# One block for three stages of an attention layer, an earlier lead, and the output weights' low halves on GpSimd

**Profile.** The page is one execution under the profiler, slowest core; times in us unless marked ns, Lnnn a source line. Parts: engine busy times, 40 slices in busy tenths (PEclk is TensorE's granted clock), DMA queues, the critical chain, the costliest instruction groups (busy, mean ns, idle before and its releaser), DMA issues. The chain is left out here.

```text
span 2323.3 us, 49625 instructions
## 1 busy us (share of the span) xinstructions
PE 2235.4 (96%) x18768; PEld 1629.6 (70%) x18768; DVE 1817.7 (78%) x2806; ACT 1543.6 (66%) x2751; POOL 1189.8 (51%) x1070
## 2 busy tenths in 40 slices
PE   8999999996999999999999999999999999988995
PEld 6888878873666666666666666666666676776774
DVE  4454434564999999999999999999999999756776
ACT  4333223424888888888888888888888888853231
POOL 1000001113777777777777777777777777841000
PEclk9999999997999999999999999999999999999997
DMA  7554336452222222221223222222122222255330
GB/s 258 156 184 153 121 104 187 151 112 90 45 45 59 62 58 46 53 67 49 55 45 75 45 59 45 74 47 59 45 72 49 59 45 44 54 158 158 92 97 29
DMA packets 330748, 197.87 MB, mean 85 GB/s; under 512 B 180580, under 2 KB 293380, under 8 KB 330532
## 3 DMA queue, kind: packets, MB, share of 16 engines
q1 hardware_dynamic: 320004, 157.59, 26.0%
q0 software_dynamic: 10528, 37.37, 5.7%
HBM read 128.68 MB, written 66.22 MB: 84 GB/s over the span
## 5 line engine op out<-in xcount | busy, mean ns | idle before, releaser
L951 POOL TENSOR_TENSOR probs_t<-probs,probs_t 128x512 f16<-128x512 f32 (+1 forms) x960 | 1105.5, 1159 | 423.2 <-ACT probs_t L1077 404.6
L1068 ACT ACTIVATE probs<-scores_below,score_scales 128x512 f32<-128x512 f32 (+1 forms) x960 | 686.3, 715 | 215.3 <-DVE scores_below L1135 208.3
L1022 PE MATMUL scores_t<-queries_pair,keys_pair 128*128 128x512 f16 (+1 forms) x2880 | 783.7, 382 | 27.7 <-PEq L264 14.1
L1040 PE MATMUL out_acc<-values_hi,probs_t 128*128 128x129 f16 (+1 forms) x7680 | 808.1, 220 | 1.2 <-POOL probs_t L951 1.2
L1040 PEld LDWEIGHTS out_acc<-values_hi,probs_t 128*128 128x128 f16 (+1 forms) x7680 | 623.9, 97 | 112.6 <-POOL probs_t L951 1.5
L1040 PE MATMUL out_acc<-values_lo,probs_t 128*128 128x128 f16 (+1 forms) x3840 | 701.5, 218 | 0.0
L1135 DVE TENSOR_TENSOR scores_below<-scores_t,row_shifts_all 128x512 f32<-128x512 f32 (+1 forms) x960 | 644.4, 675 | 57.5 <-PE scores_t L1022 57.3
L1077 ACT ACTIVATE probs_t<-probs 128x512 f16<-128x512 f32 (+1 forms) x960 | 588.9, 614 | 0.0
L190 DVE TENSOR_REDUCE piece_mins<-lead_scores 128x1 f32<-128x1024 f32 x488 | 543.7, 1114 | 32.6 <-PE lead_scores L182 28.0
L1040 PEld LDWEIGHTS out_acc<-values_lo,probs_t 128*128 128x128 f16 (+1 forms) x3840 | 377.4, 98 | 111.7 <-issue 0.4
L1022 PEld LDWEIGHTS scores_t<-queries_pair,keys_pair 128*128 128x128 f16 (+1 forms) x2880 | 258.0, 99 | 265.9 <-DVE scores_below L1135 47.4
(11 more groups left out here) (181 smaller groups left out, 1978.8 us busy)
## 6 DMA issues: line engine op xcount, KB each, us to landing
queries_scratch<-q_rows SPq DMA_DIRECT2D x32, 512.0 KB, 3.0
queries_pair<-queries_scratch SPq DMA_DIRECT2D x128, 128.0 KB, 4.4
row_shifts_all<-row_shift_scratch SPq DMA_DIRECT2D x64, 256.0 KB, 4.5
heads_scratch<-out_rows_turned SPq DMA_DIRECT2D x256, 64.0 KB, 3.8
raw_area<-heads_scratch SPq DMA_DIRECT2D x64, 256.0 KB, 2.7
fresh_area<-keys_scratch SPq DMA_DIRECT2D x16, 929.0 KB, 7.1
values_scratch<-kv_slots SPq DMA_DIRECT2D x56, 256.0 KB
fresh_area<-values_scratch SPq DMA_DIRECT2D x16, 896.0 KB
```

The source lines that it names most:

```text
L951: nc.gpsimd.tensor_tensor(pt[0:n, g % 2, c, LO, :], pe_[0:n, m % ERING, :], pt[0:n, g % 2, c, HI, :], ALU.subtract).then_inc(lo_done, 1)
L1022: last = nc.tensor.matmul(sc[0:n, m % SRING, :], ks[:, j % 2, a, c * P:c * P + n], sh.queries_of(g)[:, b, :], start=k == 0, stop=k == 2)
L1040: last = nc.tensor.matmul(oacc[:, n % 2, 0:cols], pt[0:r, g % 2, c, p, u * P:(u + 1) * P], rhs[0:r, j % 2, c, 0:cols], start=c == 0 and te ...
L1068: nc.scalar.activation(pe_[0:n, m % ERING, :], dt[0:n, m % DRING, :], ACT.Exp, scale=sh.score_scale[0:n, B + b:B + b + 1]).then_inc(e_done, 1)
```

**Timings so far.**

| | us |
|---|---|
| median of 3 runs | 2320.02 |
| lowest and highest | 2319.81 and 2324.64 |
| the profiled execution's own time | 2325.28 |
| its span in the profile | 2323.3 |
| TensorE busy (matmuls) | 2235.4 (96%) |
| VectorE busy | 1817.7 (78%) |
| ScalarE busy | 1543.6 (66%) |
| GpSimd busy | 1189.8 (51%) |

**Task.**

```python
def _L0_xattn_ref(latents, context, Wq, Wk, Wv, Wo):     # 4 x 256 latents, 4 x 1601 context rows, 512 wide
    hidden_states = jnp.concatenate([context, latents], axis=1)
    q = (latents @ Wq).reshape(b, q_len, 4, 8, 128)      # 32 heads, 4 of keys and values
    k = (hidden_states @ Wk).reshape(b, kv_len, 4, 128)
    v = (hidden_states @ Wv).reshape(b, kv_len, 4, 128)
    scores = jnp.einsum('bqhgd,bkhd->bhgqk', q, k) * scale
    attn = jax.nn.softmax(scores.astype(jnp.float32), axis=-1)
    out = jnp.einsum('bhgqk,bkhd->bqhgd', attn, v).reshape(b, q_len, 4096)
    return out @ Wo
...
x = x + _L0_xattn_ref(_layernorm(x), ctx_4096, Wq, Wk, Wv, Wo)
x = x + _L0_ffn_ref(_layernorm(x), ...)                  # quantized gate, up (512 to 256) and down (256 to 512)
return x
```

**Modification.**

- The three stages no longer open a block each: each returns five programs, and one block runs them one after the other on every engine. Nothing makes the engines meet between two stages except the kernel's own semaphores.
- The leads of the first three groups stand one query head earlier, so the last head has none.
- SyncE's order: queries of four groups, not three, are loaded in `project`; the second keys are loaded in `project` once the first are split; the row shifts of groups 0 and 1 are spread in `project` one head after their last lead, and those of group 2 at the start of `attend`.
- In `output`, the low halves of the 16 later weights are subtracted by GpSimd, not VectorE. GpSimd issues the first four loads, the six row loads and the making of the identity, and then for each weight subtracts and issues the load four further on.

```diff
-FIRST_LOADS = 2 + UPFRONT
+FIRST_LOADS = 2 + QRING
...
-        LEADS_AT = HEADS - UPFRONT * UNITS
+        LEADS_AT = HEADS - 1 - UPFRONT * UNITS
...
-            return h - LEADS_AT if h >= LEADS_AT else None
+            return h - LEADS_AT if 0 <= h - LEADS_AT < UPFRONT * UNITS else None
...
-        block = stack.enter_context(nc.Block())
-
-        @block.gpsimd
-        def _(pool):
+        def pool_program(pool):
...
             for par in range(2):
-                sp.wait_ge(q_st[par], 16 * (UPFRONT + 1))
+                sp.wait_ge(q_st[par], 16 * (QRING + 1))
...
             for t in range(5, HEADS // 2):
                 store_queries(t)
-                g = (unit(2 * t + 1) or 0) // UNITS
-                if unit(2 * t + 1) == UNITS * g + UNITS - 1:
-                    spread_of(sp, sh, r_scr, g)
...
+                if t == (KEYS_AT + KSTEPS) // 2:
+                    sp.wait_ge(sh.k_lo, KSTEPS)
+                    sp.dma_start(sh.kraw, k_scr[0, 1]).then_inc(sh.k_ld, 16)
+                for g in range(LEAD):
+                    if 2 * t + 1 == LEADS_AT + UNITS * (g + 1):
+                        spread_of(sp, sh, r_scr, g)
...
-            for h in range(LEADS_AT, HEADS):
+            for h in range(LEADS_AT // 2 * 2, HEADS):
                 pe.wait_ge(wq_lo, h + 3)
                 for half in range(2):
                     q_half(h // 2, h % 2, half)
-                    lead_piece(nc, pe, sh, sa, unit(h), half)
+                    if unit(h) is not None:
+                        lead_piece(nc, pe, sh, sa, unit(h), half)
+        return pool_program, sp_program, act_program, dve_program, pe_program
...
-            load_k(1)
+            spread_of(sp, sh, r_scr, LEAD)
             for par in range(2):
                 sp.wait_ge(sh.q_st[par], 16 * (HEADS // 2 + 1))
-            load_q(3)
...
-            for n in range(FIRST_WO, W_PIECES):
-
-                if n >= FIRST_WO + 4:
-                    pool.wait_ge(w_lo, n - 3)
-                if n == FIRST_WO + 4:
-                    make_ident()
+            def load_weights(n):
...
+            pool.wait_ge(sh.pv_done, ALL)
+            for n in range(FIRST_WO, FIRST_WO + 4):
+                load_weights(n)
             for dst, src in ((ginv[:, 0], inv_g), (ginv[:, 1], inv_u), (iinv, inv_i), (gscale[:, 0], s_wg), (gscale[:, 1], s_wu), (dscale, s_wd)):
                 pool.dma_start(dst, src.partition_broadcast(P)).then_inc(rows_ld, 16)
+            make_ident()
+            for n in range(FIRST_WO, W_PIECES):
+                pool.wait_ge(w_hi, n + 1)
+                nc.gpsimd.tensor_tensor(flat(w_split(n, LO)), flat(w_raw(n)), flat(w_split(n, HI)).bitcast(F32), ALU.subtract).then_inc(w_lo, 1)
+                if n + 4 < W_PIECES:
+                    pool.wait_ge(w_lo, n + 1)
+                    load_weights(n + 4)
...
-                    for n in weights_at(b, r):
-                        dve.wait_ge(w_hi, n + 1)
-                        nc.vector.tensor_tensor(flat(w_split(n, LO)), flat(w_raw(n)), flat(w_split(n, HI)).bitcast(F32), ALU.subtract).then_inc(w_lo, 1)
...
+        with nc.Block() as block:
+            @block.gpsimd
+            def _(pool):
+                for programs in stages:
+                    programs[0](pool)
...
```

More of the change, by code:

```diff
@@ L89, in __init__ @@
         self.q_ld = [sem(f"q_loaded{p}") for p in range(QRING)]
+        self.k_ld = sem("k_loaded")
         self.k_first, self.v_ld = sem("first_k_loaded"), sem("v_loaded")
@@ L414, in _, with sp_program @@
                     load_wq(t, par)
-        @block.sync
-        def _(sp):
+        def sp_program(sp):
             def load_wk(g):
@@ L490, in _, with act_program @@
                 store_queries(t)
-                g = (unit(2 * t + 1) or 0) // UNITS
-                if unit(2 * t + 1) == UNITS * g + UNITS - 1:
-                    spread_of(sp, sh, r_scr, g)
-        @block.scalar
-        def _(act):
+                if t == (KEYS_AT + KSTEPS) // 2:
[4 more added lines that the diff above has]
+                        spread_of(sp, sh, r_scr, g)
+        def act_program(act):
             act.sem_inc(h_hi, H_B)
@@ L602, in _, with dve_program @@
                     values_hi(nc, sh, 0, v_part(h))
-        @block.vector
-        def _(dve):
+        def dve_program(dve):
             dve.sem_inc(h_lo, H_B)
@@ L780, in _, with pe_program @@
                         shifts_of(nc, dve, sh, unit(h) // UNITS)
-        @block.tensor
-        def _(pe):
+        def pe_program(pe):
             pe.sem_inc(xt_done, KC)
@@ L892, in attend @@
         oacc = stack.enter_context(nc.psum_tensor("out_acc", [P, 2, 512], F32))
-        k_ld, v_ld = sem("k_loaded"), sh.v_ld
+        k_ld, v_ld = sh.k_ld, sh.v_ld
         q_ld = sh.q_ld
@@ L1296, in make_ident @@
                                         pattern=[[-1, P]], channel_multiplier=1).then_inc(id_made, 1)
-            pool.wait_ge(sh.pv_done, ALL)
-            for n in range(FIRST_WO, W_PIECES):
-                if n >= FIRST_WO + 4:
-                    pool.wait_ge(w_lo, n - 3)
-                if n == FIRST_WO + 4:
-                    make_ident()
+            def load_weights(n):
                 if n < PIECES:
@@ L1657, in cross_attention_ffn, with _ @@
         sh = Shared(nc, stack, sem)
-        project(nc, sem, sh, x, ctx_t, wq, wk, wv, k_scr, v_scr, q_scr, r_scr, m_scr, w_scr)
+        stages = [project(nc, sem, sh, x, ctx_t, wq, wk, wv, k_scr, v_scr, q_scr, r_scr, m_scr, w_scr)]
         entry = Entry(nc, stack)
-        attend(nc, sem, sh, entry, wo, k_scr, v_scr, q_scr, o_scr, r_scr)
-        output(nc, sem, sh, entry, x, wo, wgt, wut, wdt, (inv_g, inv_u, inv_i, s_wg, s_wu, s_wd), o_scr, out)
+        stages.append(attend(nc, sem, sh, entry, wo, k_scr, v_scr, q_scr, o_scr, r_scr))
+        stages.append(output(nc, sem, sh, entry, x, wo, wgt, wut, wdt, (inv_g, inv_u, inv_i, s_wg, s_wu, s_wd), o_scr, out))
+        with nc.Block() as block:
[3 more added lines that the diff above has]
+                    programs[0](pool)
+            @block.sync
+            def _(sp):
+                for programs in stages:
+                    programs[1](sp)
+            @block.scalar
+            def _(act):
+                for programs in stages:
+                    programs[2](act)
+            @block.vector
+            def _(dve):
+                for programs in stages:
+                    programs[3](dve)
+            @block.tensor
+            def _(pe):
+                for programs in stages:
+                    programs[4](pe)
 _INS = ["x", "ctx_4096", "L0_xattn_Wq", "L0_xattn_Wk", "L0_xattn_Wv", "L0_xattn_Wo", "L0_ffn_w_gate", "L0_ffn_w_up", "L0_ffn_w_down",
```

**Outcome.** New time over old: 0.9962, so close to no change.

The changed kernel takes 2312.53 us (median; 2309.92 to 2314.90) against 2320.02 us: 0.9962 of the time before, 95% interval 0.9946 to 0.9978. That is 7.5 us less, where 20 us were forecast, and it lies outside the range of 2291 to 2309 us. The profiled execution took 2314.26 us, with a span of 2312.4 us, 10.9 us less than the span before.

What follows compares the result with a forecast made beforehand. The prediction took TensorE's idle at two seams between the blocks, with everything behind it waiting, as what the change could win: 2320 - 14.5 - 2.5 - 2 - 1 = 2300 us, with 2291 to 2309 us for 8 in 10.

Steps and rivals of the forecast that it cites:

- the second seam: Attention to output: TensorE waits 5.52 us, but GpSimd's subtractions give back nearly all of the gain; 1 us is left.
- The first seam: Projection to attention: TensorE idles while all engines meet, waiting for SyncE's row shifts; 14.5 us off, plus 2.5 us for keys.
- an idle of 14.06 us of TensorE: After the query products: with one block the first score needs only the last head's copy; 14.5 us off.
- keys that come late behind it: Before 560 us: the next group's keys are loaded long before, so a 2.64 us idle should go; 2.5 us off.
- a stall in the projection: Near 506 us: leads' SyncE turns come one head earlier, so the 2.41 us stall should mostly go; 2 us off.
- the first two terms: Between projection and attention: 14.5 us for TensorE's idle until the engines meet and 2.5 us for late keys.
- the third term: In the projection near 506 us: the 2.41 us stall on the leads should mostly go; 2 us off.
- start of the chain: In the output: GpSimd's sixteen pieces start from 2064 us, since the row loads and the identity stand first.
- the turns of GpSimd: In the output: 2.3 us per 128x1024 subtraction, about 3.3 us a piece with issue and waits, 49 us for sixteen.
- The prediction's way to a slower kernel: In the output: GpSimd's subtraction takes 3.7 us, x comes 22 us later, 2321 us or a little above; slower 0.02.

**Why the prediction was wrong: it gave the second seam 1 us to win, and it lost 11.**

**The main cause.** The first seam is the change from projection to attention, the second that from attention to the output. By the two traces the change wins 20 us up to the first product of attention and 2 us within attention (a stretch that the change leaves alone, and that varied by up to 5 us from trace to trace), and it gives back 11 us in the output's first batch, because the low halves of the sixteen weights are now subtracted by GpSimd. Its sixteen subtractions follow each other in one chain of 52.5 us that starts 16.5 us after attention's end. From attention's end to the load of x, which the next batch's VectorE work waits for, the trace of the changed kernel has 68.9 us and that of the kernel before 57.8 us; the prediction had this load go out at about 2113 us, which is 56 us after attention's end. With the subtractions put back on VectorE and nothing else undone the same stretch is 55.6 us, and the kernel takes 2308.64 us where the changed one takes 2317.91 us on the same chip. With the whole output stage put back it is 57.2 us, and the time 0.9904 of the kernel before, against 0.9962 for the change. The stretches of the two traces nearly add up to their spans: 3.0 us in the projection, 17.1 at the seam and 2.0 in attention won, 11.1 lost, 11.0 us in all for 10.9 us of span; the medians of the times differ by 7.5 us.

**The first seam: its sum right, its items in part by luck.** The prediction took off 14.5 us for an idle of 14.06 us of TensorE between the last query product and the first scores, 2.5 us for keys that come late behind it and 2 us for a stall in the projection. From the last query product to attention's first product of probabilities and values the trace has 20.3 us after against 37.4 us before, so 17.1 us for the first two terms' 17.0. The idle of TensorE in this stretch fell by less, from 19.5 to 6.8 us: new waits of up to 3.55 us for VectorE's subtractions came in place of the old ones. Most of the rest is in the matmuls: the 48 score matmuls took 17.75 us before, at a granted clock of 0.53, 0.78 and 0.53 in their three runs, and 13.82 us after, at 1.00 until the last nine (0.56). The prediction had no term for that. What it was worth by itself is not shown, since ScalarE, busy for 18.8 of 20.5 us there, had little time to spare. The projection ended 3.0 us earlier (533.65 against 536.69 us) for the third term's 2: its stalls of 2.41 and 0.60 us on the leads are gone.

**Why the first seam paid: only half seen.** The prediction named the meeting of the engines, and SyncE as the one met for, and put the late keys at 2.5 us. With the three blocks run as one and nothing else changed, the scores started at once and then stood 16.47 us, ScalarE waiting 14.90 us for the next keys, and attention's first product came 38.0 us after the last query product, no earlier than before. The keys stood behind the row shifts in SyncE's order: a store of 2 KB, a wait for it, and a load back, 9.7 us from one issue to the other. SyncE's new order, with that load moved ahead and the leads one query head earlier, is what turned the missing meeting into time: with both, the stretch is 20.3 to 20.7 us, and the missing meeting alone is worth nothing there (the new order with the blocks kept was not run, nor the earlier leads by themselves). The prediction's split into 14.5 and 2.5 us was that of the waits in the trace, not that of the causes. That kernel with the three blocks run as one still took 0.9962 of the time before; its gain lies elsewhere than at this seam, and where stays open.

**The second seam, start of the chain: wrong by 9 us.** The prediction had GpSimd's first subtraction start 7 us after attention's end. The making of the identity, a small matrix in SBUF, stands ahead of the subtractions and waits for the last heads to be stored. In the kernel before, the block's end let nothing else run beside that store; with one block, GpSimd issues 2 MB of weights and 1.1 MB of row vectors at the same moment as SyncE issues the store. The store's four parts landed 12.2 us after their issue (median), where they took 2.2 us in the kernel before; the heads were in memory 15.9 us after attention's end. The first two loads of heads for the output took 10.5 us (median), against 2.6 us before. Held back until the store had landed, the loads let it land after 5.7 us; with the weights beside it but not the row vectors it was 10.1 us. The Trainium skill says in DMA: Bandwidth & Descriptors, Queues, rings and completion order, that each transfer engine goes round-robin between the queues it has work for, a packet at a time; by that rule a store of small packets among large ones waits, and these three landing times are in line with it, though no run here tells it from a plain sharing of the bandwidth. With VectorE subtracting, the same late store (16.3 us) did not lengthen the stretch at all, since fifteen weights then took 37.0 us. The late start costs because GpSimd's chain is too slow to catch up.

**The second seam, the turns of GpSimd: 3.5 us too short in all.** The prediction had 2.3 us for a 128x1024 subtraction, twice the 1.16 us of a 128x512 one, and 3.3 us for a turn with the load behind it: 49 us for sixteen, of which the last four have no load. Measured were 2.33 to 2.43 us for a subtraction, 0.30 us until the finished subtraction lets the load go, and 0.73 us for the issue: 3.46 us for a turn with one load, 4.2 us for the two that issue two loads, and 52.5 us in all. With only this part of the change in the kernel before, the chain was 52.6 us too, and the kernel was 1.0033 of its time. VectorE's subtraction of the same size took 1.23 us, beside 0.69 us for the heads, in gaps that it had. The prediction's way to a slower kernel was this chain too, with 3.7 us for a subtraction beside VectorE and the transfers; that did not come, GpSimd's own subtraction was hardly longer than estimated, and it was VectorE's that grew.

**What the prediction left out: VectorE is held while GpSimd subtracts.** A 128x512 subtraction of two operands in SBUF took VectorE 0.69 us before (0.68 to 0.69 us, all sixteen of the stretch) and 3.19 us in the median after, 10.26 us where four subtractions of GpSimd followed each other. TensorE waited 24.0 us for these results, against 3.6 us; 14.0 us of it were the late heads (12.7 us with VectorE subtracting the weights, where its own instructions stayed at 0.69 us), 7.3 us the instruction of 10.26 us. The Trainium skill says in SBUF — State Buffer, SBUF: two separate sides, that an instruction of VectorE with two SBUF inputs and one of GpSimd that reads SBUF take the same ports as a lock: the one that starts first gets them, and the other stands for the whole instruction. The trace agrees on the standing: in the changed kernel VectorE's op starts at 2051.46 us beside a GpSimd op that ends at 2053.37 us, and VectorE's next one starts at 2053.84 us. It does not agree on who stands. By the recorded starts VectorE's came first at 2061.06 us, 0.24 us ahead of GpSimd's at 2061.30 us, and yet it ended at 2064.27 us, 0.55 us after GpSimd's:

```profile
2061.06 3.21 DVE L1558 TENSOR_TENSOR o_split<-raw_area,o_split 128x512 fp32r<-128x512 f32 x1 [0.25 <-ACT o_split L1411]
...
2061.30 2.42 POOL L1305 TENSOR_TENSOR keys_area<-work,keys_area 128x1024 fp32r<-128x1024 f32 x1
```

How much of the 11 us this is was not measured by itself, since the same edit takes away both GpSimd's chain and the holding of VectorE. In the changed kernel two paths ended together. GpSimd's own chain has no gap, and x lands so that VectorE goes on at 2108.16 us; TensorE's last piece of the batch, late through VectorE, lets VectorE go on at 2109.38 us, 0.29 us after it could. So GpSimd's chain accounts for the lateness of x by itself, and VectorE's holding alone added 0.29 us; but by this trace a shorter chain that still held VectorE as long would have gained hardly anything, as TensorE's last piece would have been as late. That is argued from the trace, not run. With the heads stored first it cost more: GpSimd itself waited 4.83 us at its last weight, at the end of a circle from VectorE through the heads' load and ScalarE.

**The range.** The range was 9 us to either side, and steps of 9 and 3.5 us went to the same side. The sum with them is 2300 + 9.2 + 3.5, or 2313 us, and measured were 2312.53 us. That it fits so closely is luck in part: the traces also have 1 us more won in the projection and 2 us in attention, which no term forecast, and their spans differ by 3.4 us more than the medians.

**What to carry to other kernels.**

Before work goes from a fast engine with gaps to a slower one without, lay the slower engine's turns end to end, with issue and semaphore waits in them, and see what its last turn releases; and ask whether the two engines hold each other up meanwhile. A barrier between stages hides what stands behind it: take it away on paper and look for the next wait, here a load of keys behind a store and its reload in one queue; while it stood there, the first seam won nothing. A barrier also keeps transfers apart; without it a small store that the next stage reads lands late beside large loads (15.9 us after attention's end against 5.7 us when it went first).

**What the runs showed of the hardware.**

- VectorE and GpSimd in SBUF: a 0.69 us subtraction of VectorE took 3.2 us in the median beside one GpSimd subtraction of 2.4 us, and 10.26 us beside a row of four, although VectorE's instruction had started at 2093.48 us, before the first of them (2093.89 us). GpSimd's own subtractions were not longer for it: 2.33 and 2.35 us for two through which VectorE stood (4.64 us together, from 2096.25 us), and 2.41 us for one at 2086.27 us, while VectorE was idle.
- The granted clock after TensorE's idle of 14 us at the second seam: 0.54 in the stretch of the next twelve matmuls, which is the lower of its two levels (1.2 GHz of 2.4) most of the time, and they took 5.22 us, where twelve take 3.0 us at full clock.
- Four stores of 64 KB in small packets landed after 2.2 us in the kernel before and after 12.2 us beside 3.1 MB of loads.

The last two, in the windows view of the changed kernel (stretch, length, busy us and count of TensorE, weight loads, VectorE, ScalarE and GpSimd, granted clock, share of the transfer engines, GB/s) and in its transfers between 2034.5 and 2051 us:

```profile
2040.10:2054.10 14.00, 0.04 (x1) 0.07 (x1) 2.64 (x2) 3.04 (x4) 4.10 (x6) 0.68 0.79 201
2054.10:2059.30 5.20, 5.20 (x13) 4.11 (x14) 5.20 (x2) 1.58 (x2) 4.86 (x4) 0.54 0.58 180
```

```profile
work<-in_L_xattn_Wo POOLq DMA_DIRECT2D x4, 512.0 KB, 5.3
raw_area<-heads_scratch SPq DMA_DIRECT2D x2, 256.0 KB, 10.5
heads_scratch<-out_rows_turned SPq DMA_DIRECT2D x4, 64.0 KB, 12.2
```
